# Attention: the values matmuls of both halves of a batch in one piece

### What does this kernel compute?

```python
# cross attention of x [8, 128, 256] on a context [8, 128, 64]: 32 query heads, 8 key heads, head size 8
scores  = jnp.einsum('bkgsd,bktd->bkgst', qh, kh) / scale
weights = jax.nn.softmax(scores, axis=-1)
out     = jnp.einsum('bkgst,bktd->bkgsd', weights, vh)
x = x + out                    # qh of the layer-normed x; kh and vh of the context
# then a mixture of 32 experts (top 6) and a shared expert on the layer-normed x
x = x + ffn(layernorm(x))
```

### What was edited?

The values of both halves of batch b-2 are made in one piece of eight matmuls at step 2 of slot b; the piece at step 6 goes. The exponentials of half 0 must then outlive the first ones of the next batch: for even batches they are written into `act`, two buffers that the experts use later, and for odd ones into `probs` as before. `pv_done` counts once per batch.

```diff
@@ -138,6 +138,14 @@
         hid = probs[:, :, :].rearrange("p (e h) t -> p e (h t)", h=T // HALF)
         ffnT = v_all[:, :, :].rearrange("p (c b) d -> p c (b d)", c=C)
 
+        early_probs = [a[:, :].rearrange("p (k t) -> p k t", k=2) for a in act]
+
+        def probs_of(b, n):
+
+            if b % 2 == 0 and n < KV4:
+                return early_probs[n // 2][:, n % 2, :]
+            return probs[:, n, :]
+
         w1_ahead = [q[:, n, :].rearrange("p (c m) -> p c m", c=C) for q in (q_hi, q_lo) for n in range(4)]
 
         gate_last = [krep[:, n * B // 2:(n + 1) * B // 2, :].rearrange("p b d -> p (b d)") for n in range(2)]
@@ -386,18 +394,18 @@
                 pe.matmul(ps[:, 2 + n % 2, :], k_pad[b % KEY_TILES][:, half, k, :],
                           qT[p][:, half, :, :].rearrange("p g q -> p (g q)"), start=True, stop=True).then_inc(st_done, 1)
 
-            def values(b, half):
-
-                if half == 0:
-                    wait_reuse(pe, attT_ready, b)
-                if half == 0 and b == 0:
+            def values(b):
+
+                wait_reuse(pe, attT_ready, b)
+                if b == 0:
                     pe.wait_ge(v_loaded, 16)
-                pe.wait_ge(probs_ready, KV * b + KV4 * (half + 1))
-                for k in range(KV4):
-                    n = half * KV4 + k
-                    at = n * VW - half * VW // KVH
-                    last = pe.matmul(ps[k * VW:(k + 1) * VW, 5, :], v_all[:, b, at:at + VW], probs[:, n, :],
-                                     start=half == 0, stop=half == KVH - 1)
+                pe.wait_ge(probs_ready, KV * (b + 1))
+                for half in range(KVH):
+                    for k in range(KV4):
+                        n = half * KV4 + k
+                        at = n * VW - half * VW // KVH
+                        last = pe.matmul(ps[k * VW:(k + 1) * VW, 5, :], v_all[:, b, at:at + VW], probs_of(b, n),
+                                         start=half == 0, stop=half == KVH - 1)
                 last.then_inc(pv_done, 1)
 
             def turn_values(b):
@@ -420,15 +428,13 @@
                     if b > 0 and n == 1:
                         shifted_queries(b - 1, 1 - p, 1)
                     if b > 1 and n == 2:
-                        values(b - 2, 1)
+                        values(b - 2)
                     if b < B - 1 and n == (4, 6, 6, 3, 3, 3, 3)[b]:
                         queries(b + 1, 1 - p, 0)
                     if b > 1 and n == 4:
                         turn_values(b - 2)
                     if n == (5 if b > 0 else 6):
                         shifted_queries(b, p, 0)
-                    if b > 0 and n == 6:
-                        values(b - 1, 0)
                     if b == B - 1 and n in (3, 7):
                         pe.wait_ge(t1_copied, FILLS * B)
                         turn_tokens(n // 4)
@@ -552,7 +558,7 @@
                 if n == 1:
                     shifted_queries(last_b, 1, 1)
                 if n == 2:
-                    values(last_b - 1, 1)
+                    values(last_b - 1)
                 if n == 4:
                     pe.wait_ge(s_reduced, KV * B)
                     pe.wait_ge(wr_ready, 1)
@@ -562,8 +568,7 @@
                 if n == 6:
                     pe.wait_ge(fold_loaded, 16)
                     turn_logits(0)
-            values(last_b, 0)
-            values(last_b, 1)
+            values(last_b)
             layer1(0, -2, 0)
             turn_values(last_b)
             pe.wait_ge(t2_copied, KVH * B)
@@ -633,14 +638,14 @@
 
                 for n in ns:
                     if n % KV4 == 0:
-                        wait_reuse(eng, pv_done, KVH * b - 1 + n // KV4)
+                        wait_reuse(eng, pv_done, b - 1 + n // KV4)
                     eng.wait_ge(st_done, KV * b + n + 1)
-                    eng.activation(probs[:, n, :], ps[:, 2 + n % 2, :], ACT.Exp, scale=SOFTMAX_SCALE).then_inc(probs_ready, 1)
+                    eng.activation(probs_of(b, n), ps[:, 2 + n % 2, :], ACT.Exp, scale=SOFTMAX_SCALE).then_inc(probs_ready, 1)
 
             def values_of(b):
 
                 wait_reuse(eng, att_turned, b)
-                eng.wait_ge(pv_done, KVH * (b + 1))
+                eng.wait_ge(pv_done, b + 1)
                 eng.activation(attT[:, :], ps[:, 5, :], ACT.Copy).then_inc(attT_ready, 1)
 
             def q_hi_of(n):
```

### Where does the old version spend its time?

One profiled execution on the slowest core, in us unless ns is written; L12 is line 12 of the kernel. 1 busy time (PEld: TensorE's weight loads), 2 busy tenths in 40 slices (PEclk: granted clock), 3 DMA queues, 4 the chain that ended last, 5 costly groups with the idle time before them and its releaser, 6 DMA issues.

```text
span 282.9 us, 4434 instructions
## 1 busy us (share of the span) xinstructions
PE 272.6 (96%) x1344; PEld 207.6 (73%) x1344; DVE 176.2 (62%) x314; ACT 194.0 (69%) x314; POOL 101.2 (36%) x163
## 2 busy tenths in 40 slices
PE   7799899999999989999999999999999999999994
PEld 6465546555548878888888888888888888888773
DVE  2988767779867893593553554455356356445664
ACT  4758998888875395877657666675765766666721
POOL 3643564554243004453323233232333323321430
PEclk9869999999999999999999999999999999999998
DMA  6801000012010003773453454454355345552003
GB/s 195 342 9 29 13 19 17 16 34 60 0 39 21 19 0 84 279 221 125 149 182 114 143 163 138 118 173 149 117 154 175 116 141 182 169 203 103 19 22 148
DMA packets 18574, 31.11 MB, mean 110 GB/s; under 512 B 2912, under 2 KB 13280, under 8 KB 18432
## 3 DMA queue, kind: packets, MB, share of 16 engines
q1 hardware_dynamic: 18416, 30.68, 33.5%
q10 hardware_dynamic: 144, 0.26, 0.3%
HBM read 28.96 MB, written 1.18 MB: 107 GB/s over the span
## 4 chain that ended last, share of the span: by engine, by line
PE 87%; DVE 4%; ACT 3%; POOL 2%; DMA 2%; issue 1%; DVEq 0%; ACTq 0%; POOLq 0%
PE ps L541 32%; PE ps L509 31%; PE ps L367 6%; PE ps L399 5%; PE ps L386 5%; PE ps L377 2%; PE ps L488 2%; DMA x_all<-x_in 2%; PE ps L351 1%; ACT probs L638 1%; PE ps L408 1%; DVE shift L940 1%; PE ps L473 1%; DVE ln_stat L1050 1%; DVE x_all L1206 1%
## 5 line engine op out<-in xcount | busy, mean ns | idle before, releaser
L1180 DVE TENSOR_TENSOR act_lo<-act,act_hi 128x1024 fp32r<-128x1024 f32 x32 | 39.7, 1240 | 64.8 <-ACT act_hi L745 64.8
L1275 POOL TENSOR_TENSOR w_lo<-w_raw,w_hi 128x256 fp32r<-128x256 f32 x30 | 31.9, 1064 | 64.2 <-ACT w_hi L703 64.2
L1175 DVE TENSOR_TENSOR act<-probs,gate_bc 128x1024 f32<-128x1024 f32 x30 | 45.0, 1501 | 10.1 <-issue 5.2
L1281 POOL TENSOR_TENSOR w_lo<-w_raw,w_hi 128x256 fp32r<-128x256 f32 x34 | 28.7, 844 | 61.3 <-ACT w_hi L711 61.3
L940 DVE TENSOR_REDUCE shift<-ps 128x4 f32<-128x512 f32 x64 | 43.1, 684 | 11.6 <-PE ps L367 10.8
L541 PE MATMUL ps<-act_hi,w_hi 128*128 128x512 f32 x128 | 50.0, 391 | 0.3 <-POOL w_lo L1281 0.3
L541 PE MATMUL ps<-act_hi,w_lo 128*128 128x512 f32 x128 | 49.8, 389 | 0.0
L541 PE MATMUL ps<-act_lo,w_hi 128*128 128x512 f32 x128 | 49.8, 389 | 0.0
L509 PE MATMUL ps<-xT_hi,w_hi 128*128 128x512 f32 x116 | 45.4, 392 | 0.0
L509 PE MATMUL ps<-xT_lo,w_hi 128*128 128x512 f32 x116 | 45.2, 389 | 0.0
L509 PE MATMUL ps<-xT_hi,w_lo 128*128 128x512 f32 x116 | 45.1, 389 | 0.0
(11 more groups left out here) (153 smaller groups left out, 376.7 us busy)
## 6 DMA issues: line engine op xcount, KB each, us to landing
gate_bc<-gate_scratch SPq DMA_DIRECT2D x30, 512.0 KB, 4.0
w_raw<-w_in SPq DMA_DIRECT2D x68, 128.0 KB, 2.0
v_all<-v_in SPq DMA_DIRECT2D x1, 1024.0 KB, 10.3
krep<-gate_scratch SPq DMA_DIRECT2D x2, 512.0 KB, 4.7
out<-x_all SPq DMA_DIRECT2D x4, 256.0 KB, 2.3
x_all<-x_in SPq DMA_DIRECT2D x1, 768.0 KB, 6.7
krep<-krep_in SPq DMA_DIRECT2D x1, 768.0 KB, 8.1
k_pad<-k_hi SPq DMA_DIRECT2D x48, 16.0 KB, 1.8
```

What stands on the lines that cost most here:

```text
L1175: dve.tensor_tensor(act[j % 2][:, :], hid[:, slot, :], gates, ALU.mult).then_inc(act_done, 1)
L1180: dve.tensor_tensor(lo, act[j % 2][:, :], hi.bitcast(F32), ALU.subtract) \
L1275: pool.tensor_tensor(lo[:, :, :], w1_raw[j % 2][:, :, :], hi[:, :, :].bitcast(F32), ALU.subtract) \
```

### How long did it take before?

| | |
|---|---|
| time, median of 3 runs | 284.85 us (284.82 to 284.97) |
| profiled execution | 284.74 us |
| span of the trace | 282.9 us |
| PE busy | 272.6 us (96%) |
| DVE busy | 176.2 us (62%) |
| ACT busy | 194.0 us (69%) |
| POOL busy | 101.2 us (36%) |
| values matmuls (L399), share of the chain that ended last | 5% |
| ACT exponentials (L638), x64 | 37.4 us, 604 ns each |
| DVE maxima (L940), x64 | 43.1 us, 684 ns each |
| TensorE clock granted | 0.985 |

### What happened to the run time?

New time over old: 1.0087, so slower.

The changed kernel takes 287.30 us (median of 5 runs, 286.71 to 288.22) against 284.85 us. The ratio is 1.0087, 95% interval 1.0072 to 1.0102: 2.5 us slower. The profiled execution took 287.37 us with a span of 285.5 us, against 284.74 and 282.9 us.

What follows compares the result with a forecast made beforehand. TensorE paces slots from the third on, but the VectorE-GpSimd chain limits the gain: 0.15 us lost in about three full slots, 0 to 0.1 us in each other, summed as +0.4 us to 285.2 us, range 284.1 to 286.1.

Steps and rivals of the forecast that it cites:

- the 0.34 us per batch: On TensorE alone, merging the two values pieces saves one change of matmul shape: about 0.34 us per batch, 2.4 us over seven.
- the piece at step 6 hides work of VectorE: Without it score matmul 7 could start near 57.6 instead of 58.70, but VectorE's division allows only 0.7 us, not 1.2.
- the path: Full slots: reduction, GpSimd and transposes come 0.71 us sooner, the piece is 0.86 us longer; slot 8.1 to about 8.25 us.
- 0.15 us lost in each: Loss forecast for each of about three full slots, from 8.1 us to about 8.25 us.
- VectorE's division holds up the eighth maximum: VectorE is dividing from 58.18, next instruction possible about 58.52, so the chain to the transposes moves up 0.7 us, not 1.2.
- The early slots: Slots before the full ones: ScalarE's key splits bound, gain and loss nearly cancel, 0 to 0.1 us on each.
- the 1.92 us of the last batch: Time of both values halves back to back, already there for the last batch; a piece alone takes 1.06 us.
- The two buffers for the exponentials: They let exponentials 0 and 1 be written before the late values read the old ones, and cost nothing of their own.
- the 2.4 us that TensorE's own account promises: Saving on TensorE alone over seven batches, at about 0.34 us each; the forecast did not expect to see it.

### Why was the prediction wrong?

The prediction was 285.2 us, from 284.1 to 286.1, same or a little slower. Measured were 287.30 us, outside the range and on the slower side. The main cause: with all values of a batch in one piece of 1.85 us, ScalarE idles about 1.0 us each slot for that piece's end, instead of 0.24 us as in slots 4 and 5 before, and its whole queue then runs late against TensorE, which no longer has the piece at step 6 to spend the time on. With eight of ScalarE's key and weight copies moved into that idle time the changed kernel took 284.63 us, ratio 0.9997 to the kernel before (0.9983 to 1.0011), while the same move in the kernel before changed nothing (1.0000, 0.9988 to 1.0011). The second cause is the last batch, whose values now wait for all eight exponentials with nothing left to hide it: 0.85 us by the traces.

Point by point, with a slot measured from TensorE's score matmul of step 3 to the same one a slot later:

- Where the change acts. TensorE did pace the slots before (8.1 us), and on TensorE alone the merge saves about the 0.34 us per batch that were forecast: one piece is 1.85 us instead of two with 1.00 us each, and one pair of delays at its edges is gone. The Trainium skill, TensorEngine Tiling (Array Packing), Key Properties, says that a change of the tiling mode drains TensorE; the trace agrees, with about 0.1 us on either side of a piece (starts 0.33 us apart there instead of 0.23).
- The prediction said that the piece at step 6 hides work of VectorE, so that taking it out gives back 0.7 us and not its 1.2 us. That it gives back less held; the size and the engine did not. In slot 4 the next step-2 piece started 6.58 us after the one before it had ended, against 7.12 us, so 0.54 us were gained, and the piece itself was 0.87 us longer: 0.33 us lost. The piece had hidden ScalarE's queue too, as the next point shows.
- The step that failed is the path: the prediction let only the chain through VectorE and GpSimd set the full slots, at 0.15 us lost in each. ScalarE was left out of that sum. In slot 5 its queue from the sum's copy (56.10) to exponential 6 (ends near 60.3) holds nine instructions, two of them weight copies of 0.31 us each by their starts. Slots 4 and 5 took 8.44 and 8.45 us, not 8.25, and fell to 8.24 and 8.21 with those copies moved. Slot 6, which has no weight copies, took 8.23 us instead of 8.09. There the 0.15 us came out, but by luck, not for the reason given.
- That reason was that VectorE's division holds up the eighth maximum, and with it the shifted transposes. The chain itself moved as forecast once ScalarE's copies and the last wait were mended: in slot 5 the transposes came 5.36 us behind the slot's first mark instead of 6.10, so 0.74 us sooner (forecast 0.71). But it does not bind. With reciprocal and division moved behind the eighth maximum the slots did not shrink (8.22 to 8.29 us). What the rows show instead is the round trip of two score matmuls through one bank, 1.34 us from step 6 to step 0 with or without the reciprocal and the division ahead of the eighth maximum.
- The early slots. I wrote that ScalarE's key splits bound there and that gain and loss nearly cancel, 0 to 0.1 us each. I named the right engine and drew the wrong conclusion: a slot bound by ScalarE cannot use TensorE's gain, but it can feel the time for which ScalarE waits on the values. Slot 2 lost 0.70 us; slot 3, with the same wait, lost only 0.02. Ahead of slot 2 the kernel was 0.38 us later. Of this 0.08 us was there at 21.8 us already; the other 0.30 us fall where the score matmul of step 0 now stands 0.44 us for ScalarE's query copy, because the piece at step 6 no longer comes before it. With the splits moved slots 2 and 3 took 8.65 and 8.21 us.
- The stretch behind the last slot, the tail, was missing. I read the 1.92 us of the last batch as both halves back to back, and took that as the price of the new piece. I did not read that half 0 then started with four exponentials ready. The one wait for all eight lengthened the tail from 5.77 to 6.62 us. Put alone into the kernel before it cost 0.4 us (ratio 1.0020, 1.0004 to 1.0036); by the traces 0.85 us, of which 0.23 come back.
- The two buffers for the exponentials cost nothing, as forecast: put alone into the kernel before, the ratio is 0.9995 (0.9981 to 1.0008).
- The forecast's own terms, 0.15 us in three slots and 0 to 0.1 us in each other one, begin at 0.45 us; the sum of 0.4 us lies just below them. Against 2.5 us this does not matter.

The sum by the traces: 0.38 and 1.61 us up to the tail, 0.85 in the tail, 0.24 back, 2.6 us. Of the 1.99 us up to the tail 0.08 us are the kernel's start. About 0.45 us in slots 4 to 7 (0.13, 0.11, 0.14 and 0.07 us, taking slots 4 and 5 with the copies moved) remain without the copies; the rows put them to the bank's round trip, which no run tested alone. The other 1.46 us are put to ScalarE's queue: for slots 2, 4 and 5 (0.70, 0.20 and 0.24 us) by the run with the copies moved, for the 0.30 us ahead of slot 2 by the row alone, since the move does not give them back; 0.02 us lie in slot 3. With the copies moved and the last batch waiting half by half as before, the merge is worth 0.3 us (0.9981, 0.9970 to 0.9993), not the 2.4 us that TensorE's own account promises.

### What carries over to other kernels?

An operation that looks like cost on the busiest engine can be the time in which other engines catch up, here ScalarE and VectorE; before two such pieces are merged, follow each of the other engines' queues from the end of the merged piece to the first thing that the busiest engine needs from it, and count every instruction, side copies too. When a merge makes an engine idle in one place, put its side work there. And a merged piece waits for the union of its inputs: look at the last iteration, where nothing is left to hide it. The Trainium skill, Perfetto Trace Analysis, Identifying the Most-Contended Engine, has it that the engine with the highest occupancy is optimized first and that TensorE's matmul busy share is a poor measure of its headroom; here TensorE was busy 96% of the span, its busy time fell by 0.3 us, and the time rose by 2.5 us. The trace agrees with the second; as for the first, less work on the busiest engine did not make this kernel faster.

### What had not been expected of the hardware

The start of the kernel varies from run to run, and with it TensorE's granted clock. Slot 2 began at 28.30 us in the changed kernel with ScalarE's copies moved, and at 29.34 us in the same with the last batch waiting half by half, which differs only behind the last slot. Stretch 14 to 23 us of both (busy us and instructions of PE, PEld, DVE, ACT, POOL; granted clock; DMA share, GB/s), in this order:

```profile
14.00:23.00 9.00, 8.78 (x42) 6.17 (x42) 8.24 (x18) 5.92 (x13) 4.13 (x12) 0.81 0.05 13
```

```profile
14.00:23.00 9.00, 8.81 (x34) 6.04 (x34) 7.04 (x15) 5.05 (x9) 3.83 (x12) 0.65 0.06 13
```

The mean of 0.65 or 0.81 mixes the levels of 1.2 and 2.4 GHz; the more of the stretch is at 1.2 GHz, the fewer instructions fit in it. TensorE was busy for 8.8 of the 9.0 us in both. In the 4 us before, it had been busy for 2.4 us at a granted clock of 1.00 in the first and for 2.1 us at 0.94 in the second. The other traces fit in: with one piece slot 2 began at 28.19 us (0.81) and 28.62 us (0.74), with two pieces at 27.84 and 28.00 us (both 0.81), 28.06 us (0.74) and 28.24 us (0.75). The 1.0 us between the first two is larger than most effects in this study, so slots were measured from one of their own matmuls to the next, where the granted clock is 1.00. From slot 2 to the span's end the two kernels take 254.50 and 253.86 us, 0.64 us apart, while their medians differ by 0.3 us.
